# Expert results scattered onto two half-width output tensors instead of one

## The edit

The output becomes two tensors of 384 columns each, which the host joins. Each tile's result is scattered by two instructions, one a half, and each half waits only for the same half of the tile before. The stores of the middle rows in `route` are made in two halves as well, and the counts that wait for them are doubled. Matmuls, buffers and gathers stay as they are.

```diff
@@ route
-                        sp.wait_ge(mid_st[b % RB], b // RB * 16 + 16 * (b % RB == 0))
+                        sp.wait_ge(mid_st[b % RB], b // RB * 32 + 32 * (b % RB == 0))
...
-                        act.dma_start(out[b * P:(b + 1) * P, :], nrm[b % RB]).then_inc(mid_st[b % RB], 16)
+                        for c in range(2):
+                            act.dma_start(out[c][b * P:(b + 1) * P, :], nrm[b % RB][:, c * (C // 2):(c + 1) * (C // 2)]
+                                          ).then_inc(mid_st[b % RB], 16)
...
@@ experts
-            y_st = [sem(f"y_st{k}" + L) for k in range(TU)]
+            y_st = [[sem(f"y_st{c}{k}" + L) for k in range(TU)] for c in range(2)]
...
                     def added(t):
                         pool.wait_ge(y_ready, t + TU + 1)
-                        if t > 0:
-                            pool.wait_ge(y_st[(t - 1) % TU], 16 * ((t - 1) // TU + 1))
-                        pool.indirect_dma_start(out, bass.IndirectOffsetOnAxis(ap=slots[:, 2, t:t + 1].bitcast(i32), axis=0),
-                                                y_rows[t % TU], None, compute_op=ALU.add).then_inc(y_st[t % TU], 16)
+                        for c in range(2):
+                            if t > 0:
+                                pool.wait_ge(y_st[c][(t - 1) % TU], 16 * ((t - 1) // TU + 1))
+                            pool.indirect_dma_start(out[c], bass.IndirectOffsetOnAxis(ap=slots[:, 2, t:t + 1].bitcast(i32), axis=0),
+                                                    y_rows[t % TU][:, c * (C // 2):(c + 1) * (C // 2)], None,
+                                                    compute_op=ALU.add).then_inc(y_st[c][t % TU], 16)
                         if t > 0:
                             pool.sem_inc(y_free, 1)
...
@@ kernel
-    out = nc.dram_tensor("out_rows", (NP + P, C), f32, kind="ExternalOutput").ap()
+    out = [nc.dram_tensor(f"out_rows{c}", (NP + P, C // 2), f32, kind="ExternalOutput").ap() for c in range(2)]
```

More of the change, by code:

```diff
@@ L1971, in _ @@
                         if b == 0:
-                            act.dma_start(out[NP:NP + P, :], nrm[0]).then_inc(mid_st[0], 16)
+                            for c in range(2):
+                                act.dma_start(out[c][NP:NP + P, :], nrm[0][:, c * (C // 2):(c + 1) * (C // 2)]).then_inc(mid_st[0], 16)
                         if b > 0:
@@ L1981, in _ @@
                     for j in range(RB):
-                        act.wait_ge(mid_st[j], 16 * ((NB - 1 - j) // RB + 1 + (j == 0)))
+                        act.wait_ge(mid_st[j], 32 * ((NB - 1 - j) // RB + 1 + (j == 0)))
                 @block.vector
@@ L2146, in _ @@
                     added(TILES - 1)
-                    for k in range(TU):
-                        pool.wait_ge(y_st[k], n_turns * 16)
+                    for c in range(2):
+                        for k in range(TU):
+                            pool.wait_ge(y_st[c][k], n_turns * 16)
                 @block.tensor
@@ L2336 @@
           for k, a in arrays.items()}
-    out = nc.dram_tensor("out_rows", (NP + P, C), f32, kind="ExternalOutput").ap()
+    out = [nc.dram_tensor(f"out_rows{c}", (NP + P, C // 2), f32, kind="ExternalOutput").ap() for c in range(2)]
     gnn_ffn(nc, io, out)
     r = run_bass_kernel_spmd(nc, [{"in_" + k: a for k, a in arrays.items()}], core_ids=[0])
-    return r.results[0]["out_rows"][:N]
+    return np.concatenate([r.results[0][f"out_rows{c}"][:N] for c in range(2)], axis=1)
```

## The program it belongs to

```
x = x + gnn(layernorm(x), edges)                      # x is [3125, 768]
z = layernorm(x)
g, idx = top_k(router(z), 2)
gates_full = zeros(N, 8).at[rows, idx].set(softmax(g))
for e in range(8):
    W1 = w_fast1[e] + m_gate1[e] * w_slow1[e] + h_fast1[e]     # [768, 192]
    W2 = w_fast2[e] + m_gate2[e] * w_slow2[e] + h_fast2[e]     # [192, 768]
    h = square(max(z @ W1 + b1[e], 0))
    out += gates_full[:, e] * (h @ W2 + b2[e])
return x + out
```

## Baseline

| what | value |
|---|---|
| measured time, median of 3 | 2661.32 us (2656.72 to 2662.03) |
| profiled execution, its own time | 2677.26 us |
| its span | 2675.5 us |
| TensorE (PE) busy | 1958.1 us, 73% |
| VectorE (DVE) busy | 1294.4 us, 48% |
| ScalarE (ACT) busy | 696.6 us, 26% |
| GpSimd (POOL) busy | 1189.2 us, 44% |
| DMA out_rows<-ring in the chain that ended last | 10% of the span |
| scatter L2134 | 57 instructions, 90.2 us busy, mean 1583 ns; 211.5 us idle before them |

### Profiler output for the unedited kernel

The page is one execution under the profiler, slowest core; times in us unless marked ns, Lnnn a source line. Parts: engine busy times, 40 slices in busy tenths (PEclk is TensorE's granted clock), DMA queues, the critical chain, the costliest instruction groups (busy, mean ns, idle before and its releaser), DMA issues. The chain is left out here.

```text
span 2675.5 us, 35096 instructions
## 1 busy us (share of the span) xinstructions
PE 1958.1 (73%) x9881; PEld 1101.3 (41%) x9882; DVE 1294.4 (48%) x2945; ACT 696.6 (26%) x1757; POOL 1189.2 (44%) x1236
## 2 busy tenths in 40 slices
PE   2746778967777777755577967777777768898985
PEld 1324545533333333333344532222222256666664
DVE  7625657656666666666476004344343436211111
ACT  2500101211111111143122334334443343233332
POOL 5065653046666666611411146666666600233433
PEclk9868888988999899978799988898888877899998
DMA  5322321268888888876686788888888868466665
GB/s 181 96 57 57 82 54 35 89 208 277 280 278 282 274 275 278 284 251 160 177 207 162 204 264 298 302 296 296 297 302 299 296 204 310 89 123 124 122 124 89
DMA packets 166262, 540.77 MB, mean 202 GB/s; under 512 B 37841, under 2 KB 47036, under 8 KB 165922
## 3 DMA queue, kind: packets, MB, share of 16 engines
q0 software_dynamic: 91392, 377.70, 49.1%
q1 hardware_dynamic: 60242, 122.30, 13.8%
q10 hardware_dynamic: 14544, 39.82, 3.8%
HBM read 452.70 MB, written 87.01 MB: 202 GB/s over the span
## 5 line engine op out<-in xcount | busy, mean ns | idle before, releaser
L1697 PE MATMUL acc<-ring,work 128*64 128x384 f32 (+1 forms) x880 | 213.8, 574 | 89.5 <-issue 71.5
L1467 PE MATMUL acc<-ring,work 128*64 128x384 f32 x880 | 216.3, 574 | 71.2 <-issue 55.7
L901 PE MATMUL acc<-wg,work 128*128 128x384 f32 x600 | 231.9, 531 | 26.9 <-issue 19.5
L1218 PE MATMUL acc<-wg,work 128*128 128x384 f32 x600 | 215.1, 507 | 23.8 <-ACT work L1275 20.7
L1606 POOL DMA_INDIRECT ring<-feat_tab,src_t x196 | 185.4, 946 | 104.6 <-issue 46.9
L1414 POOL DMA_INDIRECT ring<-feat_tab,src_t x196 | 185.2, 945 | 104.7 <-issue 45.0
L1782 ACT ACTIVATE work<-big,edges 128x64 f32<-128x64 f32 x392 | 135.9, 427 | 341.7 <-DMA edges<-in_w_slow 326.0
L851 POOL DMA_INDIRECT edges<-score_tab,src_p x168 | 165.5, 985 | 126.9 <-PE tps L889 55.7
L1471 PEld LDWEIGHTS acc<-edges,work 128*64 128x64 f32 x882 | 127.3, 147 | 188.8 <-issue 182.1
L1444 DVE TENSOR_TENSOR ring<-ring,mps 128x768 f32<-128x768 f32 x196 | 179.4, 950 | 46.4 <-DMA ring<-feat_tab,src_t 36.3
L1665 DVE COPY work<-acc 64x384 f32<-64x384 f32 x100 | 55.9, 559 | 297.4 <-DMA edges<-in_w_slow 261.8
(11 more groups left out here) (384 smaller groups left out, 3665.6 us busy)
## 6 DMA issues: line engine op xcount, KB each, us to landing
feat_tab<-work ACTq DMA_DIRECT2D x50, 384.0 KB
ring<-lo_rows SPq DMA_DIRECT2D x49, 256.0 KB
edges<-in_w_slow SPq DMA_DIRECT2D x28, 384.0 KB, 5.3
edges<-in_w_hebb POOLq DMA_DIRECT2D x28, 384.0 KB, 7.4
edges<-in_w_fast POOLq DMA_DIRECT2D x28, 384.0 KB, 8.5
unit_sum<-edges SPq DMA_DIRECT2D x28, 384.0 KB, 5.5
out_rows<-ring ACTq DMA_DIRECT2D x26, 384.0 KB
agg_raw<-work ACTq DMA_DIRECT2D x25, 388.0 KB
```

Of the source, the lines that this page charges most:

```text
L901: m = nc.tensor.matmul(acc[:, sl * 2 + c, 0:C // 2], xT[sl][:, k, :], wg[:, k, c * (C // 2):(c + 1) * (C // 2)], start=(k == 0), stop=(k = ...
L1218: m = nc.tensor.matmul(acc[:, sl * 2 + c, 0:C // 2], xT[sl][:, k, :], wg[:, k, c * (C // 2):(c + 1) * (C // 2)], start=(k == 0), stop=(k = ...
L1467: m = nc.tensor.matmul(acc[c * WIN:(c + 1) * WIN, bank, 0:CHUNK], hot, row[:, c * CHUNK:(c + 1) * CHUNK], start=start, stop=True, skip_gro ...
L1697: m = nc.tensor.matmul(acc[c * WIN:(c + 1) * WIN, bank, 0:n], hot, row[:, c * CHUNK:c * CHUNK + n], start=start, stop=True, skip_group_che ...
```

## Timing with the edit

New time over old: 0.9838, so faster.

The changed kernel takes 2617.81 us (median of 3, 2614.94 to 2618.04) against 2661.32 us before: ratio 0.9838, 95% interval 0.9816 to 0.986, or 43.5 us less. Its profiled execution has a span of 2613.2 us.

What follows compares the result with a forecast made beforehand. It took the experts stage's chain of scatter landings as the bound, with the stage then turning at 5.6 to 5.9 us. Sum: 2661 - 35 + 2 = 2628 us; predicted 2630 us, range 2612 to 2670 us.

Steps and rivals of the forecast that it cites:

- The prediction named the chain of landings: Experts stage: each scatter waits for the one before to land, so a tile takes 6.5 us, 5.7 from start to landing.
- two chains would hide the landing: Experts stage: the change breaks the landing wait in two, so the stage should turn at 5.6 to 5.9 us.
- the turn of one half's chain: Experts stage: each half's chain turns in 1.58 + 2.8 + 0.8 = 5.2 us.
- 2.8 us for the part after GpSimd's own: Experts-stage scatter: the 4.1 us after GpSimd's 1.58 shrinks to some 2.8 us with half the bytes.
- The strongest way to a slower kernel: Experts-stage DMA: half-width adding packets take nearly full time, about 7 us a tile, kernel near 2695 us; slower overall: 0.13.
- GpSimd 5.5 us: Experts stage, possible next limit: two scatters, a gather and three gaps, 1.58 * 2 + 0.98 + 1.4 = 5.5 us.
- the DMA engines 5 us: Experts stage, possible next limit: 4.1 us a tile before, perhaps 5 with twice the scatter packets.
- TensorE 5.63 us a tile: Experts stage, possible next limit: TensorE's pace per tile, from 33.75 us for six tiles at the start.
- 50 * (6.45 - 5.75) = 35 us: Experts stage: about 50 tiles paced by the chain fall from 6.45 to 5.75 us each, 35 us less.
- The fast tiles at the start: Start of experts stage: TensorE works through a tile every 5.63 us until its three result buffers are full.
- 2 us for 26 more output stores on ScalarE: Routing stage: 26 more issues of 0.34 us, 9 us at most, mostly under ScalarE's own work, counted as 2 us.

## Review

### Why the prediction was right, and which of its terms were off

The main cause of the 43.5 us is that the scatters of successive tiles no longer have to run one behind the other. Before, a scatter with addition could start only when the one before it had landed, 5.3 to 5.85 us after that one's start, and 0.8 us later: 6.44 us a tile, of which TensorE was busy for 90%. Now GpSimd can issue work on one half while the other half's scatter is in flight, the stage falls back on TensorE's own pace, and a tile takes 5.62 us. The 56 turns and the tail became 42.5 us shorter (369.0 to 326.5 us from the first scatter to the end).

- **What bound the stage.** The prediction named the chain of landings. Right: with half of the first layer's matmuls left out of the kernel before, about 1 us of TensorE work a tile, the stretch from the first scatter to the end fell by 4.1 us, from 369.0 to 364.9, and not by 56, and the time stayed the same (ratio 0.9997, interval 0.9986 to 1.0008). All kernels with something left out or rearranged carried an extra register operation ahead of the experts stage, which seems to cost some 7 us; the kernel before did not.
- **What the split removes.** It said that two chains would hide the landing. Right, and it is the independence that counts: with the same half-width scatters tied into one chain the kernel was 37.8 us slower than before, 30.8 us of it from the first scatter on (turn 6.94 us), while whole-width scatters sent to two tensors by turns, with the sum of the two left out, gave a ratio of 0.9884, against 0.9874 for the changed kernel with the same extra register operation. As to why there is a wait at all, the Trainium skill, "DMA: Bandwidth & Descriptors", section "Two DMAs through the same engine are not ordered", says that a transfer which reads what an earlier one wrote must wait for its completion, whatever queue both are on. No run here shows this, as none scattered onto rows of a tensor while a scatter onto the same tensor was in flight.
- **How long a half takes.** It put the turn of one half's chain at 1.58 + 2.8 + 0.8 = 5.2 us. Where that chain shows alone, in the last tiles of the changed kernel, it is 4.35 + 0.71 = 5.1 us:

  ```profile
  2591.54 4.29 DMA out_rows<-ring,wg
  ...
  2596.59 4.35 DMA out_rows<-ring,wg
  ...
  2600.98 0.71 issue
  ```

  Its 2.8 us for the part after GpSimd's own was assumed, no row gave it; it measured 4.35 - 1.56 = 2.8 us, which was luck in part, and nothing hung on it, as the half chains did not pace the stage. The strongest way to a slower kernel, that a half-width row costs the DMA engines as much as a whole one, 7 us a tile, did not come about: they were busy for 4.7 us a tile. Its price was also a little high: 50 tiles at 0.55 us more are 28 us, so 2691 us with the stores and not 2695. A half landed 4.2 us after its start where both halves shared one chain, a whole one 5.6 us.
- **What binds afterwards.** It gave GpSimd 5.5 us, the DMA engines 5 us and TensorE 5.63 us a tile, and so 5.6 to 5.9 us. TensorE it was, and its 5.63 us, read over six tiles, held the pauses between some tiles already; a tile without one takes 5.41 to 5.50 us. It was busy for 193.77 of 200 us, and with 1 us less matmul a tile the changed kernel's stretch fell by 16.9 us (328.9 to 312.0). Only by 0.3 us a turn, since GpSimd stands right behind: the turn was then 5.36 us, with TensorE waiting for gathers. The DMA engines are busy for 0.83 * 5.62 = 4.7 us a tile, against 0.64 * 6.44 = 4.1 us before. With whole-width scatters on two tensors it was 0.69 * 5.76 = 4.0 us, so the extra 0.6 to 0.7 us go with the halved rows and not with the faster pace.
- **The terms that were mis-sized.** The forecast was 2630 us, the time is 2617.81. The saving was computed as 50 * (6.45 - 5.75) = 35 us. Its 5.75 us was the middle of a range, and the turn measured 5.62, at the range's lower end. And 50 was too few: the first nine scatters already started 52.0 us apart, 6.5 us a turn. The fast tiles at the start were TensorE's and only filled the buffers, so nearly all of the 56 turns were paced by the chain. The six turns left out were worth 6 * 0.7 = 4 us and the turn 56 * (5.75 - 5.62) = 7 us. 56 * (6.44 - 5.62) = 46 us, less 3 us of a longer tail (two scatters for the last tile), makes 42.5 to 43 us.
- **The routing stage.** It counted 2 us for 26 more output stores on ScalarE. No cost shows: 107.1 us before and 106.8 us after, from the first store to the first gather of the experts.

### What to carry to other kernels

Where scatters with addition must run one behind the other, the time from a scatter's start to its landing sets the pace; give them two destinations that cannot collide (column halves, or one tensor for even and one for odd tiles) and the next engine's pace takes over. The gain ends at the next engine, so price that engine from the stretch in which the chain does not yet hold it, and count the paced turns from the issuing engine's own starts, not from the engine that runs ahead of it. Splitting by columns doubles the issuing engine's work (1.56 us for a scatter of 384 columns here, 1.58 us for 768); splitting by tile does not, but the two tensors must be summed.

### What the runs showed that was not expected

- Halving the row of an adding scatter from 3,072 to 1,536 bytes left GpSimd's time as it was (1.58 and 1.56 us) and took only some 1.35 us off the time to landing: from 5.6 us (5.3 to 5.85) to 4.2 us (4.0 to 4.5) where both halves shared one chain. As an estimate, a straight line through these two gives 5.6 - 2 * 1.35 = 2.9 us at no bytes, 1.3 us beyond GpSimd's own 1.56. The Trainium skill, "DMA: Bandwidth & Descriptors", section "🔬 Anatomy of one DMA — SWDGE (gpsimd) path", states a fixed part of about 2.0 us for one transfer issued by GpSimd, and beside it the bytes at 436 GB/s. The estimate here agrees in kind for the fixed part, at 1.3 or 2.9 us, depending on whether GpSimd's part is counted. It differs for the bytes: 1.35 us for 196,608 bytes are about 145 GB/s, so half of a whole-width scatter's 5.6 us goes with its bytes. No run separated the addition, the indexed rows and the gathers in flight beside it.
- At a turn of TensorE's three-tile loop there is a pause of up to 1.0 us in which it waits for nothing that the profile shows: 12 times and 7.6 us between 2310 and 2600 us in the changed kernel, 17 times and 13.6 us in the kernel that alternates tensors. That explains most of the difference between their turns, 5.62 and 5.76 us. At that place TensorE's program loads four expert numbers into registers; whether this sets the pause was not tried.
- VectorE's multiplication by the gate (128x192) took 488 ns on average in the changed kernel, against 335 ns before. The traces show when: between 2290 and 2600 us of the changed kernel, 32 of them started 0.46 to 0.7 us after a scatter's start on GpSimd, took 0.44 to 0.67 us, and ended 1.11 to 1.13 us after that start. The others took 0.32 to 0.37 us, whether a scatter was under way or not. One example is the start at 2402.02 us, 0.49 us after a scatter's, with 0.63 us. In the changed kernel with less TensorE work GpSimd is at least as busy, but only one multiplication started at that point, and the mean was 330 ns. In the kernel before, those that started 1.19 to 1.29 us after a scatter's start took up to 0.43 us. So it is the place within the scatter and not GpSimd's load that counts. It is off the path, and what GpSimd does up to that moment no trace shows.
